# Order of weighted means and queries on VectorE, and of output projection and scores on TensorE, in front of the second-layer halves of an attention kernel

### Which function is being tuned?

```python
q, k, v = heads(h @ Wq), heads(h @ Wk), heads(h @ Wv)
attn = softmax(einsum('bhqd,bhkd->bhqk', q, k) * SCALE)
out = einsum('bhqk,bhkd->bhqd', attn, v)
h = h + out @ Wproj                      # layer 0; layer 1 the same with its own weights
# then, per token: layernorm, router logits, top 2 of 64 experts, position within the expert
```

### What was edited?

Where the heavy image of a half is in layer 0, VectorE computes its reciprocals and `oT` ahead of the light image's `qm` instead of behind it. In the halves that follow (light layer 1), TensorE issues the output projection ahead of all four blocks of scores instead of behind the first one. Halves whose light image is in layer 0 keep their order on TensorE, and halves whose heavy image is in layer 1 keep theirs on VectorE. No instruction is added or taken away.

```diff
@@ TensorE, half()
                 if heavy:
                     hp, ha, hn = heavy
-                    scores(hp, ha, hn, 0, 0)
+                    if la == 0:
+                        scores(hp, ha, hn, 0, 0)
                 if la == 1:
                     out_project(lp, 0, lnum)
                     if heavy:
+                        scores(hp, ha, hn, 0, 0)
                         scores(hp, ha, hn, 0, 1)
                         scores(hp, ha, hn, 1, 0)
                         scores(hp, ha, hn, 1, 1)
@@ VectorE, half()
                 if heavy:
                     denominators(*heavy)
+                    if heavy[1] == 0:
+                        reciprocals(*heavy)
+                        weighted_means(*heavy)
                 if more:
                     dve.wait_ge(mT_ps[lp], c2(lnum, la))
                     if la == 0:
...
                     dve.tensor_tensor(qm[lp][:, :, :], qk[lp][:, 0:2, :],
                                       bank(lp, 0, 128, 0, 2 * N).rearrange("p (g n) -> p g n", g=2), ALU.add
                                       ).then_inc(qm_ready[lp], 1)
-                if heavy:
+                if heavy and heavy[1] == 1:
                     reciprocals(*heavy)
                     weighted_means(*heavy)
```

### What does the profiler show before the change?

The page is one execution under the profiler, slowest core; times in us unless marked ns, Lnnn a source line. Parts: engine busy times, 40 slices in busy tenths (PEclk is TensorE's granted clock), DMA queues, the critical chain, the costliest instruction groups (busy, mean ns, idle before and its releaser), DMA issues.

```text
span 2780.8 us, 65951 instructions
## 1 busy us (share of the span) xinstructions
PE 2240.8 (81%) x19725; PEld 1834.6 (66%) x19726; DVE 1802.3 (65%) x5208; ACT 1056.7 (38%) x2481; POOL 1507.2 (54%) x1834
## 2 busy tenths in 40 slices
PE   4548999998999989999899998999957777778750
PEld 3436777767777677777777777677736777677750
DVE  3346777777777777777777777777744344444448
ACT  0014434444344443444434444344423444444430
POOL 0324656666566666665666656666554555555540
PEclk9769999999999999999999999999979999999985
DMA  7870000000000000000000000000014553411127
GB/s 187 193 153 11 15 20 12 11 12 13 18 11 11 12 13 16 9 9 11 10 14 9 8 10 10 14 8 9 9 46 138 169 149 106 129 38 26 26 52 197
DMA packets 182118, 133.01 MB, mean 48 GB/s; under 512 B 43036, under 2 KB 161385, under 8 KB 182088
## 3 DMA queue, kind: packets, MB, share of 16 engines
q10 hardware_dynamic: 89760, 62.00, 9.5%
q1 hardware_dynamic: 55752, 58.56, 6.9%
q0 software_dynamic: 36576, 12.07, 2.3%
HBM read 78.98 MB, written 68.51 MB: 53 GB/s over the span
## 4 chain that ended last, share of the span: by engine, by line
PE 50%; DVE 18%; issue 10%; ACT 6%; DVEq 6%; SPq 3%; POOL 3%; DMA 2%; ACTq 1%; POOLq 0%
PE ps L559 10%; PE ps L618 6%; PE ps L567 6%; PE ps L756 5%; PE ps L763 4%; PE ps L632 4%; PE ps L625 4%; DVE rt L1274 4%; PE ps L599 3%; DVEq L1414 2%; PE ps L570 2%; DVE mx L1176 2%; PE ps L608 2%; DVE qkb L1282 2%; ACT big L804 2%
## 5 line engine op out<-in xcount | busy, mean ns | idle before, releaser
L804 ACT ACTIVATE big<-ps 82x656 f32<-82x656 f32 x512 | 363.9, 711 | 846.6 <-PE ps L559 846.6
L559 PE MATMUL ps<-qm,keys 128*82 128x164 f32 x4096 | 648.2, 310 | 28.5 <-DVE qm L1329 27.0
L559 PEld LDWEIGHTS ps<-qm,keys 128*82 128x82 f32 x4096 | 574.3, 155 | 84.7 <-issue 50.8
L1176 DVE TENSOR_REDUCE mx<-ps 82x4 f32<-82x656 f32 x512 | 413.3, 835 | 129.1 <-PE ps L599 120.3
L1005 POOL DMA_INDIRECT slots_x<-x,scu x256 | 366.8, 1433 | 157.1 <-issue 156.8
L1056 POOL DMA_INDIRECT choice_y<-big,eu x228 | 239.8, 1052 | 282.4 <-DVE big L1410 135.6
L900 ACT ACTIVATE big<-ps,b1c 128x128 f32<-128x128 f32 x912 | 261.1, 368 | 345.2 <-PE ps L756 344.8
L756 PE MATMUL ps<-big,keys 128*128 128x128 f32 x1824 | 255.0, 284 | 139.7 <-DVE big L1403 136.1
L756 PEld LDWEIGHTS ps<-big,keys 128*128 128x128 f32 x1824 | 225.2, 194 | 157.6 <-issue 154.0
L1025 POOL TENSOR_TENSOR qk<-rt 128x656 f32<-128x656 f32 x64 | 143.8, 2247 | 306.9 <-DVE rt L1274 306.9
L1400 DVE COPY keys<-spare 128x512 f32 x228 | 142.9, 627 | 205.1 <-issue 138.3
(11 more groups left out here) (175 smaller groups left out, 3464.0 us busy)
## 6 DMA issues: line engine op xcount, KB each, us to landing
spare<-in_w SPq DMA_DIRECT2D x128, 256.0 KB
slots_x<-zeros ACTq DMA_DIRECT2D x4, 5289.0 KB, 55.6
big<-slots_x ACTq DMA_DIRECT2D x228, 64.5 KB
choice_y<-zeros ACTq DMA_DIRECT2D x32, 328.0 KB
store<-in_x SPq DMA_DIRECT2D x64, 108.0 KB
big<-choice_y ACTq DMA_DIRECT2D x16, 320.0 KB
spare<-choice_y ACTq DMA_DIRECT2D x16, 320.0 KB
slots_x<-x,scu POOLq DMA_INDIRECT x256, 4.2
```

The lines of the kernel that those rows point to most:

```text
L559: ins = pe.matmul(bank(p, j, HALF, g * N, (g + 1) * N), keys[p][:, j, g, s * HALF:(s + 1) * HALF], qm[p][:, g, :], start=True, stop=True)
L804: act.activation(pT[p][:, s, 4 * half:4 * half + 4, :].rearrange("p (b g) n -> p b (g n)", b=2), R[p][0:HALF, 2 * half:2 * half + 2, 0:2 * ...
L1176: dve.tensor_reduce(mx[p][:, s, :].rearrange("p (g j r) -> p j g r", g=2, j=4)[:, b:b + 2, :, HD], R[p][0:HALF, b:b + 2, 0:2 * N].rearrang ...
```

### What were the times without the change?

| what | value |
|---|---|
| time before, median of 3 | 2787.45 us (2783.56 to 2789.0) |
| profiled execution, its time | 2782.54 us |
| profiled execution, its span | 2780.8 us |
| mean granted TensorE clock | 0.937 |
| TensorE busy (PE) | 2240.8 us, 81% |
| VectorE busy (DVE) | 1802.3 us, 65% |
| ScalarE busy (ACT) | 1056.7 us, 38% |

### What happened to the run time?

The edit cost 3.1% of the run time.

| what | before | after |
|---|---|---|
| time, median of 4 runs | 2788.22 us | 2876.3 us (2868.12 to 2880.85) |
| profiled execution, its time | 2782.54 us | 2868.12 us |
| profiled execution, its span | 2780.8 us | 2866.4 us |
| mean granted TensorE clock | 0.937 | 0.897 |

The change makes the kernel 3.14% slower: ratio 1.0314, 95% interval 1.0294 to 1.0334. That is 88 us, where 36 were forecast, and above the top of the range.

The account below looks back on a forecast made before the run. TensorE was taken as the fullest engine in the attention part, its queue setting the turn of xh. A loss of 0.55 to 0.6 us at 64 boundaries, 35 to 38 us, gave 2824 us, range 2798 to 2852.

Parts of the forecast that it names:

- The output projection moves forward: At the changed boundaries, earlier reciprocals bring oT and the output projection forward about 0.63 us here, at least 0.50 us elsewhere.
- TensorE's queue, not VectorE, decides when xh is turned: Behind the output projection, four score blocks of 1.16 us each make TensorE reach the turn of xh 0.6 us later.
- The counts' wait: Behind the turn, the counts' 0.43 us wait for VectorE vanishes, but repays only about 0.05 us, as projections need turned xh.
- More idle time on TensorE: In the attention part, more idle time may bring more low-clock stretches; it stretches the range upward, with no size given.
- The strongest way to the other side: VectorE's chain, not TensorE's queue, sets the turn; its 0.5 us lead at 64 boundaries stays, about 2755 us; faster given 0.07.

### Why the prediction had the direction right and the size wrong

The main cause of the slowdown is TensorE's granted clock. In the attention loop the changed kernel falls to half clock 51 times, the kernel before 16 times. Each fall lasts about 6.8 us and costs about 2.0 us before and 1.8 us after; the additional falls make 61 of the 85 us between the two profiled executions. The new order itself, at full clock, costs the other 23 us.

**The output projection moves forward by about 0.63 us at one boundary and 0.50 us at the other.** Right: counted from the softmax sums it starts 0.64 and 0.50 us earlier.

**TensorE's queue, not VectorE, decides when xh is turned, and the turn comes 0.6 us later.** The mechanism is right. With four blocks of scores behind the output projection, xh was ready 1.1 us before TensorE turned it. With the last block moved behind the turn (and TensorE's wait for oT filled with idle products), the turn followed xh within 0.06 us, and a pair of images at full clock took 56.86 us instead of 57.75. The size was too large: the turn is 0.42 us late at the first of a pair's two boundaries and 0.54 us at the second. The four blocks of scores take 4.46 us from their start to the turn, and not four times 1.16.

**The counts' wait repays only about 0.05 us, and 0.55 to 0.6 us at each of 64 boundaries remain, 35 to 38 us.** Too high. The projections start 0.29 us late at one boundary and 0.41 us at the other, so 0.13 us is repaid (at each the turn is late by 0.13 us more than the projections). A pair at full clock takes 57.75 us against 57.00, 0.75 us more and not 1.15; that is 24 us for 32 pairs.

**More idle time on TensorE "stretches the range upward".** This is the step that failed. The clock's share was left out of the sum and put into the range with no size, and it came to 61 us, more than the 35 to 38 us that were summed. The trace of the kernel before had a price for it: pairs of images of 57.0 and 59.05 us take turns there, so one fall of the clock costs 2.05 us, and a pair has two halves in which TensorE's wait for oT (VectorE's scaled result) would lie open. By an estimate from these numbers, one fall in each such half, instead of one in two pairs, is 1.5 falls a pair more, 3.1 us, or 98 us over 32 pairs. That bound was within reach, and the range ended at 2852 us. The number of falls could not be worked out from the rows; it came to 1.6 a pair, and to two in each of the last 24 pairs.

That the falls cost the time, and that they hang on how TensorE's work lies around these boundaries, is shown by filling the wait for oT. Two idle products (matmuls whose result nobody reads) at one boundary and three at the other, nothing else changed, left the pair at full clock at 57.75 us, cut the falls from 51 to 19 and the time from 2876.3 to 2824.9 us. Two products at each boundary in the later wait for the copy of the turned xh gained nothing: 61.4 us for each pair from the fifth on, and 2887.48 us in one run. The Trainium skill, "TensorE: Matmul & The Clock Gate", section "A second HAM failure mode: psum-queue depth-cycling", describes an engine that idles briefly but often between groups of matmuls and so swings between its two clock levels. The traces before and after agree: no idle stretch of TensorE in the attention loop is longer than 0.68 us before and 0.89 us after, and the clock falls all the same.

**The strongest way to the other side, VectorE's chain everywhere the limit, 2755 us.** It did not happen, but the lead of VectorE's chain is real: with the turn of xh ahead of the last block of scores (and the wait for oT filled) a pair at full clock falls 0.14 us below the kernel before.

What starts a fall stays open. That it is the open wait for oT by itself is not shown, and three things speak against it. In the changed kernel's last 24 pairs the second output projection had no wait, as TensorE ran at half clock when it came to it, and the next fall followed all the same. With the output projection moved alone, and VectorE in its old order, the waits for oT were 1.2 and 1.4 us long, and the loop had 31 falls (14 of them longer, 10.2 us) instead of 51. And each fall but a few short ones, in all kernels measured here, begins 1.3 to 2.4 us behind another wait of TensorE, 0.68 us for the values that ScalarE copies, 10 to 14 us behind the start of the output projection; in no run was that wait filled. The old order with its idle products ahead of these halves taken out kept its pattern for 18 of 31 pairs and lost only 0.29%, so idle time ahead of the halves is not enough by itself either. The changed kernel itself ran seven pairs with three falls before it settled into two a pair.

### What carries over to other kernels?

Where TensorE is the limit, an exchange of two operations changes not only what stands ahead of what, but where TensorE is idle; price both, and take the price of a fall of the clock from pairs or turns of the kernel before that differ only in it. If an operation goes to the front to serve a chain, the operation that this chain needs next must not stand behind the work that was displaced: here one block of scores, moved behind the turn of xh, undid the whole loss of the order. Two or three idle products in an open wait of 0.6 to 0.9 us cost nothing at full clock and gave back 51 us, while two in another wait gave nothing, so their place has to be tried on the chip; and before a wait is blamed, see from the trace whether it is still open in the loop turns in which the clock falls.

### What did the runs show of the hardware?

- The stretches at half clock are alike: about 6.8 us each in the kernel before and nearly all in the changed one, with 14 longer ones (10.2 us) in each kernel where only one part of the change was made. One of 6.8 us costs about 2.05 us net in the kernel before, 1.84 us in the changed one and 2.12 us in the one with the wait filled.
- The pattern locks to the loop. The kernel before repeats 57.0 and 59.05 us from the third pair on, the changed one 61.4 us for 24 pairs, the one with the wait for oT filled 57.75, 57.75 and 62.0 us. A small change can so move the time by a step and not in proportion: 0.29 and 0.41 us at the two boundaries became 3.4 us a pair once the pattern had settled (61.4 us against 58.05 in the mean before).
- Short idle stretches go with falls: TensorE's longest in the attention loop is 0.68 us before and 0.89 us after. With five products a pair in the waits of 0.58 and 0.89 us there are 32 falls fewer of 51.
- The falls have a place. In the eight traces all of 6.8 us or more begin 1.3 to 2.4 us behind the same wait of 0.68 us, in a half with light layer 1, though the boundaries ahead of it differ by up to 1.4 us of idle time.
